# The largest slot number of a mixture-of-experts kernel: a TensorE transpose and a VectorE maximum in place of GpSimd's maximum over partitions

## The chip, the cores and the metric

The kernel runs on one core of one Trainium2 chip. The metric is device microseconds (us) for one execution of the whole program. The median of three runs of the kernel before is 220.97 us (219.51 to 223.04).

## What is computed

The reference adds two blocks to a tensor `x` of 8 sequences of 128 tokens with 256 channels (1024 tokens in all).

- A recurrent mixing block (WKV): exponentials of the normalised input weigh a second tensor `ctx`, a decaying sum runs along the 128 tokens, and a quotient of two such sums is added to `x`.
- A mixture-of-experts block: each token is normalised, 32 logits are formed, the four largest pick four experts and their weights. Each expert has a buffer of 256 slots (`CAP`). A token that is the 257th or later of its expert has no slot of its own; the reference's gather then reads the last slot in its place. Each expert computes `silu(x w_gate) * (x w_up)` and multiplies by `w2`; a shared expert does the same for all tokens. The four weighted rows, the shared row and the residual are summed.

So the kernel has to know whether any expert got more than 256 tokens. It takes the largest slot number over all 4096 picks and compares it with 256.

## The kernel before

**Stage 1 (0 to about 77 us)** runs a software pipeline over the 8 sequences (`run`, a list of steps with lags): SyncE loads inputs and zero-fills the DRAM buffer `rows_in`, ScalarE takes exponentials, VectorE runs the scan (L559) and later the choice of experts and slot numbers (L625 to L664), TensorE transposes, and GpSimd scatters each token's row to the four slots by indirect DMA (L343, 32 of them). GpSimd's queue begins with memsets and three iotas (L307 to L311), from which the identity matrix and the first scales follow.

**Between the stages (77 to 92 us)** TensorE adds up the experts' counts (L856), then does half of the shared expert (L864, L876). VectorE makes bit flags of experts with more than 128 or 192 rows (L677, L681), the slot numbers within the expert (`beyond`, L684) and their maximum in each partition (`slot_max`, L688). GpSimd, behind its last scatter, takes the maximum of `slot_max` over the 128 partitions (`partition_all_reduce`, L351) and writes it to all partitions of `slot_top`.

**Stage 2 (92 to about 204 us)** goes through the 32 experts in an order written out by hand. For each one SyncE loads the rows (L246, six buffers), TensorE transposes them (L883), ScalarE copies them to SBUF (L475), TensorE does gate and up (L896), ScalarE the silu (L480), VectorE the product (L753), TensorE the product with `w2` (L913), VectorE the copy to SBUF (L757), and GpSimd two indirect DMAs that scatter the result rows to `rows_out` (L356). At experts 10 and 14 the other half of the shared expert is done (L864), into PSUM banks 6 and 7.

Inside that order VectorE does `late_picks` right after expert 1 (L706 to L717): three operations on the picks, then a wait for `slot_top`, then `overflow` and `fix_count`. After expert 2 it does `weights_in_order` (L722 to L737). `fix_count` is read by SyncE behind expert 31 and `overflow` by GpSimd behind its last scatter. With an overflow GpSimd rewrites the late rows; it doesn't happen in these runs.

**The end (204 to 221 us)**: SyncE gathers the rows back by rank, TensorE and VectorE sum them with the weights, and the output is stored.

Of the kernel before, what the change touches and what calls it, by code (L numbers as in the profile page):

```python
# [6 lines left out]
I32 = mybir.dt.int32  # L7
U32 = mybir.dt.uint32
ALU = mybir.AluOpType
ACT = mybir.ActivationFunctionType  # L10
AX = mybir.AxisListType

P = 128
# [27 lines left out]
def xattn_moe(nc, x, ctx_in, time_decay, time_first, norm_w, gate_w, w13, w2, sh_gate, sh_up, sh_down, out):  # L41
    ctx = ExitStack()
    with ctx:
        def sb(name, shape, dt=F32):
            return ctx.enter_context(nc.sbuf_tensor(name, shape, dt))

        def sem(name):
            return ctx.enter_context(nc.semaphore(name))
# [20 lines left out]
        bit = sb("bit", [P, E])  # L69
        big = sb("big", [P, 2, E // BITS], I32)  # L70
        slot_max = sb("slot_max", [P, 1])
        slot_top = sb("slot_top", [P, 1])
        overflow = sb("overflow", [P, 1], I32)
        fix_count = sb("fix_count", [P, 1], I32)

        ident = sb("ident", [P, P])
        tri = sb("tri", [P, P], BF16)
# [77 lines left out]
        bank = [ctx.enter_context(nc.psum_tensor(f"bank{i}", [P, 512], F32)) for i in range(8)]  # L155
# [4 lines left out]
        PO = bank[6][:, 64:64 + E]  # L160
        TOT = bank[6][:, 128:128 + E]
        GWT = bank[7][:, 320:320 + HC * E].rearrange("p (h e) -> p h e", h=HC)
        COLT = bank[7][:, 256:256 + 3 * HC]
        FX = [bank[j][:, :].rearrange("p (h s) -> p h s", h=HC) for j in range(2)]
        FG = [bank[2 + j][:, :].rearrange("p (a s) -> p a s", a=2) for j in range(2)]
# [6 lines left out]
            ek_ready ekv_ready xt_ready col0_done scan_done nd_done ln_ready r0_ready dr_done recip_done y_ready yt_ready x1_ready st2_done  # L172
            mv2_done ve2_done rs2_done nm2_done one_rs2_done nb2_done n_ready base_ready nt_ready hT_ready lg_ready
            top_ready idx_done picks_copied expert_ready expo_done ew_ready esum_done rsum_done w_pick_done same_done same_w_done w_done diag_done onehot_done mask_ready
            pos_ready slots_done picked_done slot_ready own_done owned_done pick_ready fits_done last_all_done last_set slot_max_done slot_top_done overflow_done fixed pickno_ready
            sh_g sh_s sh_a tot_ready big_done bit_set halves_done beyond_done sh_y sh_b f_xt f_x f_g f_s f_a f_y f_yo tail_part res_ready tile_summed tile_ready""".split()
        s = {n: sem(n) for n in names}
        scattered = [sem(f"scattered{r}") for r in range(K)]
# [118 lines left out]
        def _(pool):  # L297
# [48 lines left out]

            run([(2, norm_scales), (4, scatter)])


            pool.wait_ge(s["slot_max_done"], 1)  # L350
            pool.partition_all_reduce(slot_top[:, :], slot_max[:, :], P, bass.bass_isa.ReduceOp.max).then_inc(s["slot_top_done"], 1)  # L351

            def scatter_out(i, e):
                pool.wait_ge(s["f_yo"], i + 1)
# [32 lines left out]
        def _(act):  # L387
# [3 lines left out]
            act.wait_ge(s["colT_ready"], 1)  # L391
            act.activation(cols6[:, :], COLT, ACT.Copy).then_inc(s["cols6_done"], 1)
            act.wait_ge(s["cols6_done"], 1)
# [8 lines left out]
            act.wait_ge(s["gwT_ready"], 1)  # L402
            act.activation(gwT[:, :, :], GWT, ACT.Copy).then_inc(s["gwT_done"], 1)
            act.wait_ge(s["cols_done"], 4)
# [104 lines left out]
        def _(dve):  # L509
# [195 lines left out]
            def late_picks():  # L705
                dve.tensor_scalar(fits[:, :, :], beyond[:, :, :], float(CAP), float(OUTSIDE), ALU.is_lt, ALU.mult)\  # L706
                    .then_inc(s["fits_done"], 1)
                dve.wait_ge(s["fits_done"], 1)
                dve.tensor_tensor(last_all[:, :].rearrange("p (b k) -> p b k", b=B), fits[:, :, :],
                                  n_row[:, :, TAG:TAG + K], ALU.add).then_inc(s["last_all_done"], 1)  # L710
                dve.scalar_tensor_tensor(out=late_all[:, :].rearrange("p (b k) -> p b k", b=B), in0=fits[:, :, :],
                                         scalar=float(OUTSIDE), in1=n_row[:, :, PICK:PICK + K], op0=ALU.add, op1=ALU.add)\
                    .then_inc(s["last_all_done"], 1)
                dve.wait_ge(s["slot_top_done"], 1)
                dve.tensor_scalar(overflow[:, :], slot_top[:, :], float(CAP), None, ALU.is_ge)\
                    .then_inc(s["overflow_done"], 1)
                dve.tensor_scalar(fix_count[:, :], slot_top[:, :], float(CAP), 1.0, ALU.is_ge, ALU.add)\  # L717
                    .then_inc(s["overflow_done"], 1)
# [46 lines left out]
            for e in range(E):  # L765
                gated(e, e % 2)
                if e in SHARED_AT:
                    shared_gated(2 + SHARED_AT.index(e))
                if e:
                    rows_out_to_sbuf(e - 1)  # L770
                if e + AHEAD < E:
                    picks_of_slots(e + AHEAD)
                if e == 1:
                    late_picks()
                if e == 2:
                    weights_in_order()
# [16 lines left out]
        def _(pe):  # L793
            pe.wait_ge(s["ident_set"], 2)
            pe.wait_ge(s["col_in"], 48)
            nc.tensor.transpose(COLT, rows6[:, :], ident[0:3 * HC, 0:3 * HC]).then_inc(s["colT_ready"], 1)
            pe.wait_ge(s["gw_in"], 16)
            pe.wait_ge(s["cols6_done"], 1)
            for h in range(HC):
                last = nc.tensor.transpose(GWT[:, h, :], gw[:, h * P:(h + 1) * P], ident[0:E, 0:E])  # L800
            last.then_inc(s["gwT_ready"], 1)
# [58 lines left out]
            def shared_gate_up(c):  # L860
                GU = FG[c] if c < 2 else SG[c - 2]
                for a in range(2):
                    for h in range(HC):
                        last = nc.tensor.matmul(GU[:, a, :].rearrange("p (b t) -> p b t", b=2), sgu[:, h, a, :],  # L864
                                                hT[:, 2 * c:2 * c + 2, h, :], start=(h == 0), stop=(h == HC - 1))
                last.then_inc(s["sh_g"], 1)
# [10 lines left out]
                last.then_inc(s["sh_y"], 1)  # L877
            pe.wait_ge(s["nd_done"], 2 * B)
            pe.wait_ge(s["big_done"], 1)

            def transpose_half(e, j, a):
                for h in range(HC):
                    last = nc.tensor.transpose(FX[j][:, h, a * P:(a + 1) * P], xg[e % XB][:, a, h * P:(h + 1) * P],  # L883
                                               ident[:, :])
                return last

            def rows_to_channels(e, j, second):
                pe.wait_ge(xg_in[e % XB], 16 * (e // XB + 1))
                with pe.If(second != 0):
                    transpose_half(e, j, 1)  # L890
                transpose_half(e, j, 0).then_inc(s["f_xt"], 1)
# [8 lines left out]
            def gate_up(e, j, second, third):  # L900
                if e % (E // W13L) == 0:
                    pe.wait_ge(w13_in[e // (E // W13L)], 16)
                pe.wait_ge(s["f_x"], e + 1)
                with pe.If(third != 0):
                    gate_up_slots(e, j, CAP)
                with pe.Else():
                    with pe.If(second != 0):
                        gate_up_slots(e, j, MORE)
                    with pe.Else():
                        gate_up_slots(e, j, P)  # L910
# [5 lines left out]
            def down(e, j, second):  # L916
                if e % (E // W2L) == 0:
                    pe.wait_ge(w2_in[e // (E // W2L)], 16)
                pe.wait_ge(s["f_a"], e + 1)
                with pe.If(second != 0):  # L920
                    down_half(e, j, 1)
                down_half(e, j, 0).then_inc(s["f_y"], 1)
# [4 lines left out]
            def second(e):  # L927
                return flags[0][expert(e) // BITS] & (1 << expert(e) % BITS)

            def third(e):  # L930
                return flags[1][expert(e) // BITS] & (1 << expert(e) % BITS)

            rows_to_channels(0, 0, second(0))
            for e in range(E + 1):
                if e + 1 < E:
                    rows_to_channels(e + 1, (e + 1) % 2, second(e + 1))
                if e < E:
                    gate_up(e, e % 2, second(e), third(e))
                if e in SHARED_AT:
                    shared_gate_up(2 + SHARED_AT.index(e))  # L940
                if e:
                    down(e - 1, (e - 1) % 2, second(e - 1))
# [40 lines left out]
```

## Time and profile before

| what | value |
|---|---|
| median of three runs | 220.97 us (219.51 to 223.04) |
| profiled execution | 222.77 us, span 221.0 us |
| PE (TensorE) busy | 134.7 us, 61% |
| DVE (VectorE) busy | 114.9 us, 52% |
| POOL (GpSimd) busy | 106.4 us, 48% |
| ACT (ScalarE) busy | 80.7 us, 36% |
| DMA moved | 46.50 MB, mean 210 GB/s |

No engine is busy the whole time; the stages have different limits. A "busy" share leaves out the instructions of the sequencers (waits, branches, register work). "Idle before" in a row is the time that the engine stood still ahead of an instruction, with what ended it: another engine's instruction, a DMA, "issue" where the profile shows nothing that was waited for, or "remote" where a semaphore came at a time at which no instruction of the profile ends. A row of a stretch gives its length, the busy time (with the count of instructions) of PE, PEld, DVE, ACT and POOL, the mean granted clock of TensorE as a share of full speed, the DMA engines' busy share and GB/s. The span is shorter than the execution's time by 1.77 us.

### The profile page before, as it was taken

The page shows a single profiled execution, that of the slowest core. Times are in us where ns is not written, and L with a number is a line of the kernel's source. Part 1 is how long each engine was busy: PE and PEld are TensorE (multiplying, and loading weights), DVE is VectorE, ACT ScalarE, POOL GpSimd, SP SyncE. Part 2 cuts the span into 40 slices and gives each one's busy share as a digit, 9 for nine tenths or more (in the row PEclk, how much of TensorE's full clock was granted, in tenths as well). Part 3 has the DMA queues.
Part 4 walks back from the last instruction along what each step waited for, and adds up shares of the span by engine and source line. Part 5 has one row for each costly group of instructions (what it writes and reads, how often), then busy time and mean ns, then how long its engine had stood idle before and what let it go on. Part 6 is the DMA issues. An engine that isn't in the chain of part 4 may idle for free.

```text
span 221.0 us, 2707 instructions
## 1 busy us (share of the span) xinstructions
PE 134.7 (61%) x671; PEld 111.5 (50%) x671; DVE 114.9 (52%) x398; ACT 80.7 (36%) x226; POOL 106.4 (48%) x133
## 2 busy tenths in 40 slices
PE   0013344445543480979489969497599959396673
PEld 0002233333432460677379859385597948285452
DVE  1028889999985510449253464253534555151362
ACT  2031577765544220155244472443534342300002
POOL 2052011677878773006726657367365747367000
PEclk9999999999999998599958999859589979979699
DMA  5999999999999436646395775255243511014995
GB/s 148 301 350 340 340 340 344 349 371 377 368 375 366 149 122 173 194 119 185 107 280 152 207 225 147 66 148 152 69 128 93 153 47 61 15 46 140 359 320 192
DMA packets 42801, 46.50 MB, mean 210 GB/s; under 512 B 4169, under 2 KB 40725, under 8 KB 42780
## 3 DMA queue, kind: packets, MB, share of 16 engines
q1 hardware_dynamic: 37584, 37.17, 55.2%
q0 software_dynamic: 4608, 8.54, 11.1%
q10 hardware_dynamic: 588, 0.53, 0.7%
q8 instruction: 11, 0.18, 0.4%
q14 instruction: 10, 0.08, 0.1%
HBM read 27.95 MB, written 22.45 MB: 228 GB/s over the span
## 4 chain that ended last, share of the span: by engine, by line
PE 32%; issue 20%; POOL 12%; DVE 11%; another core or an unknown queue 9%; ACT 8%; DMA 6%; ACTq 0%; POOLq 0%; DVEq 0%
PE bank L896 13%; PE bank L913 8%; POOL rows_in L343 7%; PE bank L883 6%; DMA w_all<-rows_out 3%; ACT xT L475 3%; DMA rows_out<-w_all,pick_idx 3%; PE bank L876 2%; DVE S L559 2%; POOL rows_out L356 2%; PE bank L956 1%; DVE act_t L753 1%; DVE w_all L757 1%; ACT sg L480 1%
## 5 line engine op out<-in xcount | busy, mean ns | idle before, releaser
L356 POOL DMA_INDIRECT rows_out<-w_all,pick_idx x64 | 62.5, 976 | 49.6 <-DVE w_all L757 32.3
L896 PE MATMUL bank<-xT,w_all 128*128 128x128 f32 (+2 forms) x256 | 47.0, 333 | 10.7 <-ACT xT L475 8.3
L896 PEld LDWEIGHTS bank<-xT,w_all 128*128 128x128 f32 x256 | 41.0, 215 | 14.3 <-issue 13.9
L753 DVE TENSOR_TENSOR act_t<-sg,bank 128x256 f32<-128x256 f32 x32 | 13.4, 420 | 48.6 <-ACT sg L480 33.1
L475 ACT ACTIVATE xT<-bank,cols 128x256 f32<-128x256 f32 x64 | 26.7, 471 | 28.1 <-PE bank L883 22.0
L913 PE MATMUL bank<-w_all,act_t 128*128 128x256 f32 x92 | 30.3, 441 | 10.3 <-DVE act_t L753 10.3
L343 POOL DMA_INDIRECT rows_in<-n_row,slot_all x32 | 31.8, 993 | 9.3 <-issue 9.3
L480 ACT ACTIVATE sg<-bank 128x256 f32<-128x256 f32 x32 | 12.3, 384 | 37.7 <-PE bank L896 20.3
L913 PEld LDWEIGHTS bank<-w_all,act_t 128*128 128x128 f32 x92 | 18.0, 217 | 14.1 <-issue 13.0
L757 DVE COPY w_all<-bank 128x512 f32<-128x512 f32 x32 | 22.0, 686 | 4.2 <-PE bank L913 1.9
L883 PE MATMUL bank<-ident,xg 128*128 128x128 f32 x92 | 17.5, 305 | 0.0
L883 PEld LDWEIGHTS bank<-ident,xg 128*128 128x128 f32 x92 | 13.8, 161 | 4.4 <-issue 1.4
L829 PE MATMUL bank<-ident,n_row 128*128 128x128 f32 x16 | 5.5, 448 | 16.0 <-ACT n_row L442 16.0
L334 POOL TENSOR_TENSOR rs<-ve,neg_half 128x2 f32<-128x2 f32 x8 | 5.7, 714 | 18.1 <-DVE ve L621 18.1
L956 PE MATMUL bank<-w_all,v_all 128*128 128x256 f32 x32 | 9.4, 451 | 5.1 <-DMA w_all<-rows_out 5.1
L788 DVE SCALAR_TENSOR_TENSOR base_all<-w_all,base_all 128x256 f32<-128x256 f32 x16 | 6.7, 479 | 10.2 <-DMA w_all<-rows_out 10.2
L821 PE MATMUL bank<-ident,Y 128*128 128x128 f32 x16 | 5.5, 445 | 10.2 <-DVE Y L596 7.8
L829 PEld LDWEIGHTS bank<-ident,n_row 128*128 128x128 f32 x16 | 2.3, 204 | 17.3 <-ACT n_row L442 17.3
L956 PEld LDWEIGHTS bank<-w_all,v_all 128*128 128x128 f32 x32 | 6.9, 224 | 7.7 <-DMA w_all<-rows_out 6.6
L559 DVE TENSOR_TENSOR_SCAN S<-decay,bank 128x512 f32<-128x512 f32 x8 | 9.7, 1211 | 1.1 <-PE bank L813 1.1
L813 PE MATMUL bank<-ident,ek 128*128 128x128 f32 x16 | 5.4, 439 | 7.1 <-DVE ekv L553 7.1
L864 PE MATMUL bank<-hT,sgu 128*128 128x256 f32 x32 | 9.0, 439 | 0.0
(117 smaller groups left out, 192.6 us busy)
## 6 DMA issues: line engine op xcount, KB each, us to landing
w_all<-in_L_ffn_w_dram SPq DMA_DIRECT2D x12, 1024.0 KB, 9.4
rows_in<-xT SPq DMA_DIRECT2D x32, 264.0 KB, 7.3
xg<-rows_in SPq DMA_DIRECT2D x32, 264.0 KB
w_all<-rows_out SPq DMA_DIRECT2D x3, 1024.0 KB, 6.9
rows_out<-w_all,pick_idx POOLq DMA_INDIRECT x64, 6.3
w_all<-rows_out SPq DMA_DIRECT2D x4, 256.0 KB, 5.3
x_all<-in_x_dram SPq DMA_DIRECT2D x1, 768.0 KB, 5.6
v_all<-in_ctx_dram SPq DMA_DIRECT2D x1, 768.0 KB, 8.3
```

The lines of the kernel that those rows point to most:

```text
L343: pool.indirect_dma_start(rows_in, bass.IndirectOffsetOnAxis(ap=slot_all[:, b, k:k + 1], axis=0), n_row[:, b, :], None)\
L356: pool.indirect_dma_start(rows_out, bass.IndirectOffsetOnAxis(ap=pick_idx[:, e, a:a + 1], axis=0), yo[e][:, a, :], None, bounds_check=PICK ...
L475: last = act.activation(xT[:, j, h, :], FX[j][:, h, :], ACT.Copy, scale=nw[:, h:h + 1])
L480: act.activation(sg[:, j, :], FG[j][:, 0, :], ACT.Silu).then_inc(s["f_s"], 1)
L559: dve.tensor_tensor_scan(S[:, j].rearrange("p a h t -> p (a h t)"), decay[:, :, :, :].rearrange("p a h t -> p (a h t)"), XT[j].rearrange(" ...
L753: dve.tensor_tensor(act_t[:, j, :], sg[:, j, :], FG[j][:, 1, :], ALU.mult).then_inc(s["f_a"], 1)
L757: dve.tensor_copy(yo[expert(e)], FY[e % 2]).then_inc(s["f_yo"], 1)
L864: last = nc.tensor.matmul(GU[:, a, :].rearrange("p (b t) -> p b t", b=2), sgu[:, h, a, :], hT[:, 2 * c:2 * c + 2, h, :], start=(h == 0), s ...
L883: last = nc.tensor.transpose(FX[j][:, h, a * P:(a + 1) * P], xg[e % XB][:, a, h * P:(h + 1) * P], ident[:, :])
L896: last = nc.tensor.matmul(FG[j][:, a, 0:slots], w13_all[:, expert(e), h, a, :], xT[:, j, h, 0:slots], start=(h == 0), stop=(h == HC - 1))
L913: return nc.tensor.matmul(FY[j][:, a, :], act_t[:, j, a * P:(a + 1) * P], w2_all[:, expert(e), :], start=True, stop=True)
L956: last = nc.tensor.matmul(FT[q], diag[:, q, r, :], G[r][:, SUMS_DVE + q, :], start=False, stop=(r == K - 1))
```

## The change

The GpSimd instruction `partition_all_reduce` goes. In its place TensorE transposes `slot_max` (128 partitions, one column) into a row of 128 numbers in PSUM bank 7, and VectorE takes the maximum of the row. `slot_top`, `overflow` and `fix_count` shrink to one partition. Since bank 7 also takes the last part of the shared expert, TensorE waits for the maximum ahead of that part.

```diff
-        slot_top = sb("slot_top", [P, 1])
-        overflow = sb("overflow", [P, 1], I32)
-        fix_count = sb("fix_count", [P, 1], I32)
+        slot_top = sb("slot_top", [1, 1])
+        overflow = sb("overflow", [1, 1], I32)
+        fix_count = sb("fix_count", [1, 1], I32)
...
+        TOPT = bank[7][0:1, 384:384 + P]
...
-            pool.wait_ge(s["slot_max_done"], 1)
-            pool.partition_all_reduce(slot_top[:, :], slot_max[:, :], P, bass.bass_isa.ReduceOp.max).then_inc(s["slot_top_done"], 1)
-
             def scatter_out(i, e):
...
                     .then_inc(s["last_all_done"], 1)
+                dve.wait_ge(s["topT_ready"], 1)
+                dve.tensor_reduce(slot_top[:, :], TOPT, AX.X, ALU.max).then_inc(s["slot_top_done"], 1)
                 dve.wait_ge(s["slot_top_done"], 1)
...
             pe.wait_ge(s["nd_done"], 2 * B)
             pe.wait_ge(s["big_done"], 1)
+            pe.wait_ge(s["slot_max_done"], 1)
+            nc.tensor.transpose(TOPT, slot_max[:, :], ident[:, :]).then_inc(s["topT_ready"], 1)
...
                 if e in SHARED_AT:
+                    pe.wait_ge(s["slot_top_done"], 1)
                     shared_gate_up(2 + SHARED_AT.index(e))
```

## Rows read from the trace of the kernel before

**Rows 1.** The page's chain of waits, shares of the span by engine.

```profile
PE 32%; issue 20%; POOL 12%; DVE 11%; another core or an unknown queue 9%; ACT 8%; DMA 6%; ACTq 0%; POOLq 0%; DVEq 0%
```

**Rows 2.** The chain in order of time: start, length (us), what.

```profile
2.24 9.23 issue
...
79.09 8.83 another core or an unknown queue
...
88.84 3.78 PE bank L876 x8
92.61 0.87 PE bank L883 x4
...
103.45 0.33 DVE act_t L753
```

**Rows 3.** Timeline of GpSimd, 84 to 102 us: start, length, instruction, idle before.

```profile
84.73 0.96 POOL L343 DMA_INDIRECT rows_in<-n_row,slot_all  x1 [0.30 <-issue]
91.86 0.38 POOL L351 PARTITION_ALL_REDUCE slot_top<-slot_max  x1 [6.17 <-issue]
100.40 1.20 POOL L356 DMA_INDIRECT rows_out<-w_all,pick_idx  x1 [8.17 <-DVE w_all L757]
```

**Rows 4.** Timeline of VectorE, 81 to 104 us.

```profile
81.54 0.19 DVE L688 TENSOR_REDUCE slot_max<-beyond 128x1 f32<-128x32 f32 x1
...
98.89 0.69 DVE L757 COPY w_all<-bank 128x512 f32<-128x512 f32 x1 [0.32 <-PE bank L913]
...
100.34 0.18 DVE L711 SCALAR_TENSOR_TENSOR late_all<-fits,n_row 128x32 int32<-128x32 f32 x1
...
100.45 0.15 DVE L715 TENSOR_SCALAR overflow<-slot_top 128x1 int32<-128x1 f32 x1
...
103.37 0.41 DVE L753 TENSOR_TENSOR act_t<-sg,bank 128x256 f32<-128x256 f32 x1
```

**Rows 5.** Timeline of VectorE, 76 to 78 us: a reduction of 128 numbers.

```profile
76.82 0.29 DVE L658 TENSOR_TENSOR picked<-onehot,slots 128x128 f32<-128x128 f32 x1
...
77.14 0.29 DVE L664 TENSOR_REDUCE slot_all<-picked 128x4 int32<-128x128 f32 x1
```

**Rows 6.** TensorE's transposes L883: durations (ns, min/median/max), first row, stretch 88 to 94.

```profile
L883 PE MATMUL bank<-ident,xg x92: 272/273/421, 92.4 to 187.4; 128*128 128x128 f32 x92
...
92.41 1.49 PE L883 MATMUL bank<-ident,xg 128*128 128x128 f32 x6
...
88.00:94.00 6.00, 5.06 (x14) 3.67 (x14) 2.72 (x8) 1.10 (x4) 0.38 (x1) 0.51 0.62 182
```

**Rows 7.** The start, and GpSimd's sequencer rows at L307 and L351.

```profile
L307 POOLq MODIFY_POOL_CONFIG  x2: 11/11/11, 2.2 to 2.2; - x2
...
L351 POOLq MODIFY_POOL_CONFIG  x2: 37/37/37, 85.9 to 86.0; - x2
...
2.26 0.47 SPq L211 DMA_DIRECT2D x_all<-in_x_dram  x1
...
x_all<-in_x_dram SPq DMA_DIRECT2D x1, 768.0 KB, 5.6
...
16.44 2.05 DVE L518 BATCH_NORM_STATS2 st<-x_all 128x6 f32<-128x256 f32 x6
...
18.96 1.19 DVE L559 TENSOR_TENSOR_SCAN S<-decay,bank 128x512 f32<-128x512 f32 x1
```

**Rows 8.** Two waits of ScalarE for TensorE, and VectorE's for ScalarE (total, times, longest).

```profile
77.08 5.25 PE L864 MATMUL bank<-hT,sgu 128*128 128x256 f32 x16
87.94 0.66 ACT L465 ACTIVATE sg<-bank 128x256 f32<-128x256 f32 x2 [8.85 <-remote]
...
153.52 0.97 POOL L356 DMA_INDIRECT rows_out<-w_all,pick_idx  x1 [0.30 <-issue]
156.00 0.38 ACT L480 ACTIVATE sg<-bank 128x256 f32<-128x256 f32 x1 [3.48 <-remote]
...
DVE act_t L753 <- ACT sg L480: 33.1, 14, 5.8
```

More of the change, by code:

```diff
@@ L174, in xattn_moe @@
             top_ready idx_done picks_copied expert_ready expo_done ew_ready esum_done rsum_done w_pick_done same_done same_w_done w_done diag_done onehot_done mask_ready
-            pos_ready slots_done picked_done slot_ready own_done owned_done pick_ready fits_done last_all_done last_set slot_max_done slot_top_done overflow_done fixed pickno_ready
+            pos_ready slots_done picked_done slot_ready own_done owned_done pick_ready fits_done last_all_done last_set slot_max_done topT_ready slot_top_done overflow_done fixed pickno_ready
             sh_g sh_s sh_a tot_ready big_done bit_set halves_done beyond_done sh_y sh_b f_xt f_x f_g f_s f_a f_y f_yo tail_part res_ready tile_summed tile_ready""".split()
```

## The prediction

> **What bounds the kernel now.** I read the page's chain of waits first. No engine holds the span: TensorE has 32% of it, GpSimd 12%, VectorE 11%, and 9% stand against a releaser that the profile doesn't know [rows 1]. So a change is worth what it moves on the chain around its own place, and I read that place next, in order of time [rows 2]. At 77 to 92 us the chain is a wait of ScalarE for TensorE's half of the shared expert (8.83 us), then TensorE's L876 and, at 92.61, the first transposes of stage 2. GpSimd isn't in it there. From 92 us on the chain passes through VectorE's products as well, for one at 103.45.
>
> The third view is GpSimd's own timeline [rows 3]. Its last scatter ends at 84.73 + 0.96 = 85.69. Then it stands still for 6.17 us with nothing that it waits for, does the maximum in 0.38 us, ends at 92.24, and stands still again for 8.17 us until VectorE has copied the first expert's rows. The 6.17 us belong to the maximum: two short rows of its own line, L351, stand at 85.9 to 86.0 [rows 7], after which nothing runs for 91.86 - 86.0 = 5.9 us. So the instruction that goes costs GpSimd 6.55 us, not 0.38.
>
> **What it removes.** Who waits for these 6.55 us? Two things. VectorE reads `slot_top` for `overflow` at 100.45 [rows 4], 8.2 us after 92.24. GpSimd's next instruction starts at 100.40, after the copy that ends at 98.89 + 0.69 = 99.58 [rows 3, 4]. Both have over 7 us of cover, so I take the gain as zero; without that cover it would be up to 6.55. The first scatter may drop from 1.20 to the 0.97 us of a later one [rows 3, 8]; GpSimd is idle around it, so that is worth nothing on the path.
>
> The Trainium skill (GPSIMD Engine Reference, section 2.1, Instruction dispatch) puts the first call of a freshly loaded GpSimd routine at about 6 us with no instruction of its own in the profile, and the 5.9 us here agree. By that figure alone the change would give back 6 us, 221.5 - 6 = 215.5 us in all; by the rows the 6 us lie beside other work.
>
> **What it adds to TensorE.** One transpose, between the shared expert's L876 and the first L883. Its wait for `slot_max` is met: that is written at 81.54 + 0.19 = 81.73 [rows 4], and nothing behind it would start before 92. The nearest rows are L883's own: six in 1.49 us, the last one lasting 0.42, so (1.49 - 0.42)/5 = 0.21 us apiece at a mean granted clock of 0.51, the lower of the two levels (1.2 GHz) [rows 6]. Bounds: 0, if it slips into the end of L876, and 0.42, its whole duration. I take 0.21, since it stands in line with the transposes that the chain names. The stationary side has only one column here, which no row shows and which should not lengthen it.
>
> **What it adds to VectorE.** A maximum over 128 numbers, and a wait for it by the next instruction. The trace has such a pair: a 128-number operation and the one that depends on it start 0.32 us apart, and the 128-number reduction itself lasts 0.29 [rows 5]. Today `overflow` starts 0.11 us behind `late_all` (100.45 - 100.34) [rows 4]; then the maximum starts there and `overflow` 0.32 later. Bounds: 0.19, the reduction of 32 numbers [rows 4], and 0.61 (0.32 + 0.29) if reading PSUM across one partition is slow. I take 0.32. Its wait for the transpose is met some 7 us earlier. Queued behind it are expert 2's product and all later work of VectorE; that stretch runs nearly without a gap up to the product at 103.37, which the chain names at 103.45 [rows 2, 4], so the 0.32 reach the path there.
>
> The edits without weight: `overflow` and `fix_count` on one partition instead of 128 still take one short instruction each (0 to -0.15 us [rows 4]). The waits of TensorE ahead of the shared expert at experts 10 and 14 are for a maximum that was taken at expert 1; they cost 0 to 0.30 us each, the gap between two instructions of GpSimd being the nearest row [rows 8], and I take 0, covered by TensorE's own waits. No DMA is added, removed or moved, and on SyncE's and GpSimd's queues nothing else changes its place.
>
> **Sum.** 0.21 + 0.32 - 0 = +0.53 us. The profiled execution took 222.77 us (span 221.0), so 223.3 for it; it lies 1.8 us above the median of the three runs. On the median: 220.97 + 0.53 = **221.5 us**, +0.2%, no change that can be told: the runs of one kernel differ by 1.6% (219.51 to 223.04), and about 2% is what a measurement here tells from no change.
>
> **Rivals.**
> - *GpSimd's quiet ends a wait sooner.* TensorE's rows of L864 end at 77.08 + 5.25 = 82.33, yet ScalarE, which waits for them, starts at 87.94, and the profile can't say what released it [rows 8]. The like wait at 156.00 ends 156.00 - (153.52 + 0.97) = 1.51 us behind the last of a run of scatters; this one ends 87.94 - 85.69 = 2.25 us behind the last scatter, while the silent 5.9 us have begun. If GpSimd's activity holds TensorE's signal, the change gives back 2.25 - 1.51 = 0.74, at most 2.25 us: 219.3 to 220.8. For it: the place. Against: the wait began at 82.33, before. Within 2% either way.
> - *The start gets shorter.* The same silent stretch stands ahead of the first iota, 9.23 us on the chain [rows 2], behind the same kind of pair of rows, of L307 [rows 7]. If it is there because the last execution left GpSimd with what `partition_all_reduce` needs, it goes too. The next bound would be the input that lands at 2.26 + 5.6 = 7.9, and 18.96 - 16.44 = 2.52 us of statistics behind it, so the scan now at 18.96 would start at 10.4: 8.5 us less [rows 7], 220.97 + 0.53 - 8.5 = 213.0. For it: nothing else of the start depends on the change. Against: the code of the start is the same, and it may pay whatever was there before.
> - *The 6.55 us are on the path by some way that I don't see* (transfers that they slow down): up to 220.97 + 0.53 - 6.55 = 215.0. Against: over 7 us of cover on both sides [rows 3, 4].
> - *One more long wait in stage 2: slower.* VectorE's products wait 14 times for ScalarE, 33.1 us in total, the longest 5.8 us, and behind the long ones stand such late signals of TensorE [rows 8]. A shift of half a microsecond at the start of stage 2 can set one more of them; it decides from the point where a run of GpSimd's scatters comes to lie over TensorE's burst for an expert. One of the longest: 221.5 + 5.8 = 227.3. For it: their places look set by chance. Against: the new work is small, and a shift can as well remove one.
>
> That the change doesn't do what it says I give no weight: no other instruction stands on L351.
>
> **How the numbers follow.** The forecast has 0.68, the quiet that ends a wait sooner 0.12, the shorter start 0.08, the hidden path 0.04, the added wait 0.08. Faster by over 2% (under 216.6) takes the shorter start and the hidden path, 0.12; slower by over 2% (above 225.4) the added wait, 0.08; within 2% the rest, 0.80. The range holds the forecast and the first rival: from 219.3, lowered by the 1.5 us by which the lowest run lies under the median, 217.8; up to 220.97 with the upper bounds 0.42 + 0.61 and the 2.1 us of the highest run, 224.1, and 224.4 with a wait at expert 10.
>
> **What would show it.** Right: GpSimd idle from about 85.7 until its first scatter to `rows_out`; one transpose of about 0.2 us ahead of L883; a reduction of about 0.3 us ahead of `overflow` with no idle time before it; the start up to 11.5 us as it is now. Wrong: ScalarE's L465 clearly earlier than 2.25 us behind the last scatter; an iota at L307 before 11 us; TensorE's transpose or VectorE's maximum standing in a wait; another count of long waits ahead of L753. The forecast fails if GpSimd's silent stretch slows other engines' transfers or signals while it lasts.

## The result

The changed kernel takes 213.7 us (median of ten runs, 210.2 to 215.87); the kernel before 221.78 us in the same series (219.51 to 223.6). The ratio is 0.9565, 95% interval 0.9499 to 0.9631: faster by about 4%, outside the predicted range of 217.8 to 224.4. Executions of one kernel fall into a faster and a slower state; the ratio compares those in the faster one and the medians hold all ten, so the gain is 9.6 us by the ratio (8.2 to 11.1, as shares of 221.78) and 8.1 us by the medians. The profiled execution took 215.58 us, span 213.8.

The gain is at the start, 70 us ahead of the edit. First the chain of waits of the changed kernel, by engine and then in order of time (start, length, what):

```profile
PE 38%; issue 19%; DVE 12%; POOL 9%; DMA 9%; ACT 6%; another core or an unknown queue 6%; SPq 1%; ACTq 0%; POOLq 0%; DVEq 0%
```

```profile
2.26 5.49 DMA x_all<-in_x_dram
7.77 2.07 DVE st L516 x6
...
71.81 7.48 another core or an unknown queue
...
80.20 3.78 PE bank L876 x8
84.20 0.87 PE bank L885 x4
```

Where 9.23 us of GpSimd's silence stood [rows 2], the chain now begins with the load of `x`. The middle looks as it did: a wait of ScalarE, L876, the first transposes, 7 to 9 us earlier.

The start's and GpSimd's rows, which answer to [rows 3, 7]: the sequencer's pair by its line, then the timeline.

```profile
L308 POOLq MODIFY_POOL_CONFIG  x2: 11/11/11, 2.1 to 2.2; - x2
...
2.23 0.15 POOL L308 IOTA iota_e<- 128x32 f32 x1
...
7.77 2.06 DVE L516 BATCH_NORM_STATS2 st<-x_all 128x6 f32<-128x256 f32 x6 [0.46 <-DMA x_all<-in_x_dram]
...
10.29 1.19 DVE L557 TENSOR_TENSOR_SCAN S<-decay,bank 128x512 f32<-128x512 f32 x1
...
76.04 0.96 POOL L344 DMA_INDIRECT rows_in<-n_row,slot_all  x1 [0.30 <-issue]
...
93.28 1.00 POOL L354 DMA_INDIRECT rows_out<-w_all,pick_idx  x1 [16.27 <-DVE w_all L757]
```

The pair of rows ahead of the first iota is still there, at the same 2.1 to 2.2 us. But the iota follows at 2.23 and not at 2.24 + 9.23 = 11.47. The first scan starts at 10.29 in place of 18.96 [rows 7]: 8.67 us earlier. That accounts for the whole gain: it lies between the 8.1 us of the medians and the 9.6 us of the ratio. In the middle the 6.17 us of silence and the maximum are gone, and GpSimd is idle for 16.27 us instead.

The added work, answering to [rows 4, 6], as timeline rows:

```profile
83.78 0.42 PE L881 MATMUL bank<-ident,slot_max 128*1 128x128 f32 x1
83.99 1.49 PE L885 MATMUL bank<-ident,xg 128*128 128x128 f32 x6
...
86.57 2.92 PE L898 MATMUL bank<-xT,w_all 128*128 128x192 f32 x8 [1.09 <-ACT xT L473]
...
91.80 0.69 DVE L757 COPY w_all<-bank 128x512 f32<-128x512 f32 x1
...
93.42 0.27 DVE L713 TENSOR_REDUCE slot_top<-bank 1x1 f32<-1x128 f32 x1
...
93.73 0.14 DVE L715 TENSOR_SCALAR overflow<-slot_top 1x1 int32<-1x1 f32 x1
```

The transpose delays the next one by 83.99 - 83.78 = 0.21 us, the maximum delays `overflow` by 93.73 - 93.42 = 0.31 us. From the first scan (8.67 us earlier) to the first transposes of stage 2 (92.41 - 83.99 = 8.42 us earlier) the distance barely moves.

### The profile page after: what moved, and what is told of

It reads as the page before. It is cut to its first block, busy times and chain, and to the rows that moved or that the text cites. A ratio compares the mean times of both kernels' runs of the same rounds, so it can differ in the third digit from the quotient of the medians.

```text
span 213.8 us, 2707 instructions
## 1 busy us (share of the span) xinstructions
PE 133.7 (63%) x672; PEld 110.7 (52%) x672; DVE 114.9 (54%) x399; ACT 81.2 (38%) x226; POOL 106.4 (50%) x132
## 3 DMA queue, kind: packets, MB, share of 16 engines
q0 software_dynamic: 4608, 8.54, 11.5%
## 4 chain that ended last, share of the span: by engine, by line
PE 38%; issue 19%; DVE 12%; POOL 9%; DMA 9%; ACT 6%; another core or an unknown queue 6%; SPq 1%; ACTq 0%; POOLq 0%; DVEq 0%
PE bank L898 16%; PE bank L915 9%; POOL rows_in L344 8%; PE bank L885 5%; DMA w_all<-rows_out 3%; DMA rows_out<-w_all,pick_idx 3%; DMA x_all<-in_x_dram 3%; PE bank L864 2%; ACT xT L473 2%; PE bank L876 2%; DVE S L557 2%; PE bank L959 2%; DVE act_t L753 2%; DVE w_all L757 1%
## 5 line engine op out<-in xcount | busy, mean ns | idle before, releaser
L898 PE MATMUL bank<-xT,w_all 128*128 128x128 f32 (+2 forms) x256 | 46.4, 330 | 13.1 <-issue 7.8
L898 PEld LDWEIGHTS bank<-xT,w_all 128*128 128x128 f32 x256 | 40.1, 210 | 16.4 <-issue 15.7
L753 DVE TENSOR_TENSOR act_t<-sg,bank 128x256 f32<-128x256 f32 x32 | 13.4, 419 | 48.8 <-ACT sg L478 33.8
L915 PE MATMUL bank<-w_all,act_t 128*128 128x256 f32 x92 | 28.5, 418 | 9.3 <-DVE act_t L753 5.3
L478 ACT ACTIVATE sg<-bank 128x256 f32<-128x256 f32 x32 | 12.3, 385 | 33.1 <-PE bank L898 23.5
L915 PEld LDWEIGHTS bank<-w_all,act_t 128*128 128x128 f32 x92 | 16.7, 203 | 13.0 <-issue 11.9
L864 PE MATMUL bank<-hT,sgu 128*128 128x256 f32 x32 | 10.1, 479 | 0.0
```

The costliest lines, as they stand in the source:

```text
L478: act.activation(sg[:, j, :], FG[j][:, 0, :], ACT.Silu).then_inc(s["f_s"], 1)
L753: dve.tensor_tensor(act_t[:, j, :], sg[:, j, :], FG[j][:, 1, :], ALU.mult).then_inc(s["f_a"], 1)
L898: last = nc.tensor.matmul(FG[j][:, a, 0:slots], w13_all[:, expert(e), h, a, :], xT[:, j, h, 0:slots], start=(h == 0), stop=(h == HC - 1))
L915: return nc.tensor.matmul(FY[j][:, a, :], act_t[:, j, a * P:(a + 1) * P], w2_all[:, expert(e), :], start=True, stop=True)
```

## The experiments

Theory A: the pair of rows costs its 6 to 9 us only when GpSimd last worked with other routines than those asked for, and what it last worked with is carried over from one execution to the next. The kernel before ends with the routines of `partition_all_reduce`, so every execution pays at its first iota. Rivals: B, the gain comes from the middle; C, a program that holds that instruction pays at its start whatever else it does; D, the gain is the way of TensorE and VectorE as such. The runs were made in three sets, each with the kernel before beside them: its medians were 221.39, 221.63 and 222.36 us (216.43 to 226.48 over all), and a ratio below is to the kernel before of the same set. The code cuts leave out declarations. A difference of 2 us between two kernels is not settled by so few runs.

**e1: the old maximum at the end of the changed kernel.**

```diff
...
+            pool.wait_ge(s["slot_max_done"], 1)
...
             for i in range(E):
                 scatter_out(i, expert(i))
+            pool.partition_all_reduce(unused[:, :], slot_max[:, :], P, bass.bass_isa.ReduceOp.max).then_inc(s["unused_done"], 1)
```

> The changed kernel, and behind GpSimd's last scatter to rows_out the old maximum over partitions once more, into a tile that nobody reads. Theory A (what GpSimd last did in the execution before decides whether the pair of rows ahead of the first iota costs 9.2 us or nothing): the start is as in the kernel before, the iota at about 11.5 us, and the time goes up by the 8.7 us by which the first scan had moved, to about 222 us, although nothing before 190 us differs; the pair with its 6 us at the end lies beside the gathers and costs nothing. Rival B (the gain comes from the middle, where GpSimd's 6.55 us slowed others): the middle is as in the changed kernel, about 214 us. Rival C (a program that holds the maximum anywhere pays at its start): as A here, about 222.

Measured: 223.39 us (221.12 to 225.57), ratio to the kernel before 1.0181 (0.9965 to 1.0398). The rows of its two pairs by their lines, then GpSimd and the first scan from the timeline:

```profile
L309 POOLq MODIFY_POOL_CONFIG  x2: 11/11/11, 2.2 to 2.2; - x2
...
L364 POOLq MODIFY_POOL_CONFIG  x2: 54/54/54, 203.6 to 203.6; - x2
...
11.54 0.16 POOL L309 IOTA iota_e<- 128x32 f32 x1 [9.36 <-issue]
...
19.02 1.19 DVE L560 TENSOR_TENSOR_SCAN S<-decay,bank 128x512 f32<-128x512 f32 x1
...
202.36 0.98 POOL L355 DMA_INDIRECT rows_out<-w_all,pick_idx  x1 [0.30 <-issue]
210.36 0.39 POOL L364 PARTITION_ALL_REDUCE unused<-slot_max  x1 [7.02 <-issue]
```

One instruction whose result nobody reads, at 210 us of 221, brings the silence back 200 us earlier in the program. B falls: the middle is the changed kernel's, and the time is the old one as far as these runs tell. The end's own 7.02 us lie beside the gathers; whether they cost anything there, the interval of the ratio leaves open.

**e2: one more iota at the end of the kernel before.**

```diff
...
             for i in range(E):
                 scatter_out(i, expert(i))
+            pool.iota(unused[:, :], [[1, E]], base=0, channel_multiplier=0,
+                      allow_small_or_imprecise_dtypes=True).then_inc(s["unused_done"], 1)
```

> The kernel before with its maximum on GpSimd left in place, and one more iota behind GpSimd's last scatter, into a tile that nobody reads. Theory A: the iota leaves GpSimd as the start needs it, so the first iota comes at about 2.2 us, the first scan at about 10.3, and the time is about 221.8 - 8.7 = 213.1 us with the 6.2 us silence still in the middle and another one at the end beside the gathers. Rival B: the middle is unchanged, about 222. Rival C: the maximum is in the program, so the start is unchanged, about 222.

Measured: 211.88 us (210.5 to 214.11), ratio 0.9681 (0.9495 to 0.9867). Its timeline of GpSimd, with the first scan and the first transposes of stage 2:

```profile
2.47 0.16 POOL L308 IOTA iota_e<- 128x32 f32 x1 [0.28 <-issue]
...
10.41 1.19 DVE L562 TENSOR_TENSOR_SCAN S<-decay,bank 128x512 f32<-128x512 f32 x1
...
76.21 0.96 POOL L344 DMA_INDIRECT rows_in<-n_row,slot_all  x1 [0.30 <-issue]
...
83.41 1.53 PE L886 MATMUL bank<-ident,xg 128*128 128x128 f32 x6 [1.12 <-issue]
...
84.09 0.38 POOL L352 PARTITION_ALL_REDUCE slot_top<-slot_max  x1 [6.92 <-issue]
...
94.10 1.20 POOL L357 DMA_INDIRECT rows_out<-w_all,pick_idx  x1 [9.63 <-DVE w_all L760]
...
191.84 0.98 POOL L357 DMA_INDIRECT rows_out<-w_all,pick_idx  x1 [0.30 <-issue]
200.84 0.16 POOL L365 IOTA unused<- 128x32 f32 x1 [8.02 <-issue]
```

The maximum stays on GpSimd, with 6.92 us of silence in the middle and 8.02 at the end, and still the start is short and the time is the changed kernel's. C falls, and so does D. With e1 this shows theory A: nothing but what GpSimd did last differs in what a start can see, and it stands at the other end of the program. That it is the execution before which leaves this behind, and not something settled from the program's text when it is loaded, is the plainest reading; no run put a different program in between.

**e3: no maximum at all.**

```diff
-            pool.partition_all_reduce(slot_top[:, :], slot_max[:, :], P, bass.bass_isa.ReduceOp.max).then_inc(s["slot_top_done"], 1)
+            pool.memset(slot_top[:, :], 0.0).then_inc(s["slot_top_done"], 1)
```

> The kernel before without any maximum over partitions: GpSimd writes a zero to slot_top instead, so the overflow is not looked for; nothing is added on TensorE or VectorE. Theory A: the start shortens as in the changed kernel and the added 0.2 us of TensorE and 0.3 us of VectorE are missing: about 213.2 us, at most 1 us under the changed kernel. If the added work costs more than its own rows (by a shift of the long waits in stage 2), this kernel is 2 us or more under the changed one. Rival B: about 213 too, so this run tells only the price of the added work, and against e2 that of the silence in the middle.

Measured: 214.76 us (211.79 to 216.59). It writes a zero to `slot_top` and so leaves out the test for an overflow. It has none of the added work and is not below the changed kernel. So nothing here says that the added work costs 2 us; whether it costs its 0.5 this can't tell.

**e4: the maximum by GpSimd's plain reduction, at the old place.**

```diff
-            pool.partition_all_reduce(slot_top[:, :], slot_max[:, :], P, bass.bass_isa.ReduceOp.max).then_inc(s["slot_top_done"], 1)
+            pool.tensor_reduce(slot_top[0:1, :], slot_max[:, :], AX.C, ALU.max).then_inc(s["slot_top_done"], 1)
...
```

> The kernel before with the maximum still on GpSimd at the same place, but by its plain reduction over partitions in place of partition_all_reduce. Theory A, if this instruction needs no pair of rows of its own: no silence in the middle, the first iota at about 2.2 us, about 213 us plus nothing for the reduction, which lies in 14 us of GpSimd's idle time. If it does need one, both silences stay and the time is about 222. Rival D (the gain is TensorE's and VectorE's way of taking the maximum as such): about 222 us.

Measured: 212.82 us (211.2 to 214.93), ratio 0.9738 (0.9641 to 0.9835). Its timeline of GpSimd, with the same two rows as in e2:

```profile
2.25 0.15 POOL L307 IOTA iota_e<- 128x32 f32 x1
...
10.55 1.19 DVE L559 TENSOR_TENSOR_SCAN S<-decay,bank 128x512 f32<-128x512 f32 x1
...
76.37 0.96 POOL L343 DMA_INDIRECT rows_in<-n_row,slot_all  x1 [0.30 <-issue]
77.35 0.29 POOL L351 CROSS_LANE_REDUCE slot_top<-slot_max 128x1 f32<-128x1 f32 x1
...
83.58 1.53 PE L883 MATMUL bank<-ident,xg 128*128 128x128 f32 x6 [0.91 <-issue]
```

The reduction needs no pair of its own, follows the last scatter at once and takes 0.29 us. One changed call gives what the change gave, with no work for TensorE and VectorE. Against e2, which has the silence in the middle (211.88), e4 without it (212.82) is not faster: of the 6.55 us in the middle nothing shows at the end, within the scatter of the runs. The rows say the same for the first transposes: from the first scan to them it is 83.41 - 10.41 = 73.00 us in e2 and 83.58 - 10.55 = 73.03 in e4.

**e5 and e6: the added work sixteen times more.**

```diff
+            for _ in range(16):
+                nc.tensor.transpose(TOPT, slot_max[:, :], ident[:, :])
             nc.tensor.transpose(TOPT, slot_max[:, :], ident[:, :]).then_inc(s["topT_ready"], 1)
```

```diff
...
+                for m in range(16):
+                    dve.tensor_reduce(unused[:, m:m + 1], TOPT, AX.X, ALU.max)
                 dve.tensor_reduce(slot_top[:, :], TOPT, AX.X, ALU.max).then_inc(s["slot_top_done"], 1)
```

> The changed kernel with 17 transposes of slot_max in a row in place of one. If TensorE's added work stands on the path as the prediction's sum has it, at 0.21 us apiece at the lower clock level, 16 more add 3.4 us to the changed kernel's 213.7: 217.1 us. If it is covered (TensorE waits behind it anyway), the time stays at 213.7 within its scatter of some 2 us.

> The changed kernel with 17 reductions of the transposed row on VectorE in place of one (the 16 others into numbers that nobody reads). If VectorE's added work stands on the path, at 0.2 to 0.3 us apiece, 16 more add 3 to 5 us: 217 to 219 us. If the stretch behind expert 1 has slack, or a later wait for TensorE takes the delay up, the time stays at 213.7 within some 2 us.

Measured: e5 214.53 us (213.59 to 215.15), e6 215.02 (211.99 to 216.37); the changed kernel had 213.7, and 214.27 as e7 in another set. By these medians 0.3 to 0.8 us of e5's added work and 0.8 to 1.3 us of e6's are left at the end. By the ratios it is more: 0.9666 (0.9591 to 0.9741) and 0.9733 (0.9659 to 0.9806) against the changed kernel's 0.9565, so 2.2 and 3.7 us. How much of such work reaches the end is therefore not settled by these runs. The timeline of e5 with its stretch 80 to 94 us, then that stretch of the changed kernel, then three rows of e3:

```profile
84.00 2.87 PE L882 MATMUL bank<-ident,slot_max 128*1 128x128 f32 x16
...
86.81 0.82 PE L887 MATMUL bank<-ident,xg 128*128 128x128 f32 x6
...
89.05 1.56 PE L900 MATMUL bank<-xT,w_all 128*128 128x192 f32 x8 [1.42 <-ACT xT L473]
...
92.99 0.69 DVE L757 COPY w_all<-bank 128x512 f32<-128x512 f32 x1 [0.39 <-PE bank L917]
...
80.00:94.00 14.00, 12.05 (x64) 9.61 (x65) 5.38 (x18) 4.24 (x11) 0.00 (x0) 0.79 0.53 165
```

```profile
80.00:94.00 14.00, 12.71 (x57) 10.97 (x58) 6.16 (x26) 4.54 (x12) 0.72 (x1) 0.65 0.46 134
```

```profile
87.14 1.56 PE L896 MATMUL bank<-xT,w_all 128*128 128x192 f32 x8 [1.29 <-ACT xT L475]
...
91.01 0.69 DVE L757 COPY w_all<-bank 128x512 f32<-128x512 f32 x1 [0.32 <-PE bank L913]
...
80.00:94.00 14.00, 11.98 (x62) 10.00 (x63) 7.31 (x28) 5.59 (x16) 1.21 (x2) 0.80 0.55 165
```

Sixteen more transposes put the first rows of expert 0 back by 86.81 - 83.99 = 2.8 us, but its first result only by 92.99 - 91.80 = 1.2 us. The granted clock of that stretch is 0.79 in place of 0.65, and the first gate-and-up took 1.56 us where the changed kernel's took 2.92: TensorE was back at the upper of its two levels sooner. That the transposes brought this about is not shown: e3, which has none, has 0.80 and 1.56 us in its trace too. Against e3 the first result of e5 comes 92.99 - 91.01 = 2.0 us later. The sixteen maxima of e6 hold VectorE for 3.2 us, and TensorE then stands still for 3.04 us until VectorE has an expert's product:

```profile
91.33 3.24 DVE L715 TENSOR_REDUCE unused<-bank 1x1 f32<-1x128 f32 x16
...
95.63 0.70 PE L918 MATMUL bank<-w_all,act_t 128*128 128x256 f32 x2 [3.04 <-DVE act_t L756]
```

So this delay does reach TensorE. Yet the same execution took 211.99 us, the shortest of e6, so in its time the delay can't be told.

**e7 and e8: the changed kernel again, and e4 with both loads of `x` first.**

```diff
...
-                if lo == 0:
-                    sp.dma_start(gw[:, :], gate_w).then_inc(s["gw_in"], 16)
-                sp.dma_start(v_all[:, lo:hi, :], vv[:, lo:hi, :]).then_inc(s[v_in], 16)
+            sp.dma_start(gw[:, :], gate_w).then_inc(s["gw_in"], 16)
+            for lo, hi, x_in, v_in in ((0, FIRST, "x0_in", "v0_in"), (FIRST, B, "x1_in", "v1_in")):
+                sp.dma_start(v_all[:, lo:hi, :], vv[:, lo:hi, :]).then_inc(s[v_in], 16)
...
```

> The changed kernel itself, beside the next one on the same chip. Theory A: about 213.7 us, the first scan at 10.3 us.

> The kernel of e4 (the maximum by GpSimd's plain reduction), and the second load of x issued right behind the first, ahead of gate_w and ctx. With the silence at the start gone, the first scan waits for that load (7.75 us in the changed kernel). If it lands some 0.9 us earlier, by the issue times 1.3 in place of 2.26, the scan starts at about 9.4 us in place of 10.3 and the time is about 1 us under e4's 212.8 and the changed kernel; if ctx, now later, ends the wait instead, nothing is gained or 1 us is lost. Without any gain from the order this run says whether the plain reduction differs from the changed kernel by the 0.5 us of work on TensorE and VectorE that it spares.

Measured: e7 214.27 us (211.65 to 217.57), e8 215.51 (212.7 to 216.41). In e7 the first scan starts at 10.14 us, as expected. Over the changed kernel and e2 to e7 it lies between there and 11.48 us (e3), as the statistics of `x`, which wait for its load, start between 7.62 and 8.96; so the start gains 7.5 to 8.8 us. TensorE's added transpose costs nothing in e7's trace: an idle time of 0.92 us follows it, as 0.91 us stand at the same place in e4, which has no transpose.

```profile
81.85 0.42 PE L881 MATMUL bank<-ident,slot_max 128*1 128x128 f32 x1
...
83.19 1.53 PE L885 MATMUL bank<-ident,xg 128*128 128x128 f32 x6 [0.92 <-issue]
```

In e8 `gate_w` becomes late (timeline):

```profile
6.80 0.42 PE L800 MATMUL bank<-ident,gw 32*128 32x32 f32 x2 [1.47 <-DMA gw<-in_L_ffn_gate_w_dram]
...
7.38 1.08 ACT L411 ACTIVATE ek<-x_all,nb,rstd 128x256 f32<-128x256 f32 x2
...
8.10 0.43 DVE L553 TENSOR_TENSOR ekv<-ek,v_all 128x256 f32<-128x256 f32 x1 [1.54 <-ACT ek L411]
8.44 2.05 DVE L518 BATCH_NORM_STATS2 st<-x_all 128x6 f32<-128x256 f32 x6
...
10.95 1.19 DVE L559 TENSOR_TENSOR_SCAN S<-decay,bank 128x512 f32<-128x512 f32 x1
```

`gate_w`, now behind the large load of `x`, took 5.0 us to land in place of 2.4. TensorE's product with it starts at 6.80 (4.53 in the changed kernel), and ScalarE's `ek` comes behind that. So VectorE's product of `ek` with `ctx` starts at 8.10 where it started at 6.88, the statistics queue behind it, and the scan comes at 10.95 and not at 9.4. Nothing is gained, as in the second branch of the expectation, but the load that became late is `gate_w` and not `ctx`; an order that keeps `gate_w` ahead of the large load was not run. No version here beats the changed kernel beyond the scatter, and e8 doesn't tell the 0.5 us of added work either.

## Why the prediction was wrong

*The removed 6.55 us in the middle gain nothing*: borne out within the scatter. e2 and e4 differ by that silence, and the one that has it is not slower; the intervals of their ratios don't exclude a share of 2 or 3 us.

*The added 0.21 + 0.32 us*: the rows show 0.21 and 0.31. In e7, the same kernel, the 0.21 us lie ahead of an idle time and cost nothing. Whether the rest reaches the end of the path stays open: of sixteen times as much 0.3 to 0.8 us (TensorE) and 0.8 to 1.3 us (VectorE) arrived by the medians, 2.2 and 3.7 us by the ratios.

*"On SyncE's and GpSimd's queues nothing else changes its place", and with it "the start up to 11.5 us as it is now"*: the step that failed. A term of -8.67 us is missing from the sum. I worked the change out inside one execution, from the edit onward, and costed the pair at the first iota as part of the program's text, which the edit doesn't touch. But whether that pair costs 9.2 us or nothing is set by the last routines that GpSimd used, and the removed instruction was the last one to bring in others. Of the measured gain, 8.1 us by the medians and 9.6 us by the ratio, it is all that the rows show.

*The rival "the start gets shorter"* had the mechanism, the next bound and the size: `x` landing at 7.9 us (measured 7.77), the scan at 10.4 (10.29), 8.5 us less (8.67), 213.0 us in all (213.7). I gave it 0.08. What spoke against it, that the start "may pay whatever was there before", had no row behind it. For it stood that the kernel before holds two such pairs, one for the iotas and one for the maximum, with no third one behind the maximum [rows 7]: if each brings in what the next instruction needs, the execution ends on the wrong side of the first pair every time. That should have made it the likelier case, or nearly so.

*GpSimd's quiet ends a wait sooner*: no. In the changed kernel ScalarE's L463 starts 79.31 - (76.04 + 0.96) = 2.31 us behind the last scatter, as against 2.25 before. In e2, with the silence, its first silu of the shared expert stands even slightly ahead of the last scatter's end at 76.21 + 0.96 = 77.17 (the changed kernel's row, then e2's):

```profile
79.31 0.66 ACT L463 ACTIVATE sg<-bank 128x256 f32<-128x256 f32 x2 [7.50 <-remote]
```

```profile
77.13 0.38 ACT L468 ACTIVATE sg<-bank 128x256 f32<-128x256 f32 x1 [6.88 <-remote]
```

In e8 it starts at 76.31, before the last scatter does (76.74). What releases this wait stays open; it isn't the end of GpSimd's last scatter.

*One more long wait in stage 2*: VectorE's products wait 15 times, 33.8 us, for ScalarE in the changed kernel, 14 times and 33.1 us before [rows 8]. The longest is 4.9 us, so nothing of 5.8 us was added. *The hidden path* (215.0 us) came close in time and is wrong in its cause, by e2.

## What to carry to other kernels

An execution can begin in the state in which the one before left GpSimd: when an instruction that needs other routines goes or moves, look at the start as well as at its own place, and read the first and the last such pair of the program as neighbours. If it has to stay, follow it by a cheap instruction of the usual kind where the engine is idle, as e2 does at the end, or use an instruction that needs no pair, as e4 does. A stall that sits at the very start, where everything waits for it, is worth its length up to the next bound, here 8.67 of 9.23 us; the 6 to 8 us in the gaps of the middle and the end showed no cost that these runs can tell.

## What the runs showed of the hardware

- The pair MODIFY_POOL_CONFIG goes with 9.2 and 9.4 us of silence at the starts of the kernel before and of e1, with 6.2 us in the middle of the kernel before [rows 3], 6.9 us in e2's middle and 7.0 and 8.0 us at the ends of e1 and e2. At the starts of the changed kernel, e2 and e4, where GpSimd's last such need had been the same, at most 0.3 us stand there. That the pair costs nothing in this case, and that what GpSimd last worked with counts across executions, is what e1 and e2 show. The rows of the pair don't tell the two cases apart: 11 ns each at the starts of the kernel before and of the changed one. The Trainium skill (GPSIMD Engine Reference, section 1.1, Terminology) says that `ModifyPoolConfig` brings a loadable library of GpSimd routines into the cores' instruction memory at run time.
- A plain maximum over 128 partitions of one number each took GpSimd 0.29 us (e4), the `partition_all_reduce` 0.38 and the silence ahead of it.
- TensorE's granted clock fell to the lower of its two levels while TensorE stood idle ahead of L876 (0.87 in the stretch 78 to 80 us of the changed kernel, 0.50 behind it) and came back after a time that differs between traces: in the stretch 86 to 88 us it is 0.50 in the changed kernel and in e7, the same kernel, but 1.00 in e3. The first gate-and-up, in that stretch, took 2.92 us in the first two and 1.56 in e3.
